# A four-layer graph network on one core: who makes the outputs of rounds 3 and 7, and where the small products stand

## The diff under test

In rounds 3 and 7 ScalarE makes the outputs of both groups of the last pair: A's behind its scaling of the next A, B's behind its scaling of the next B. In round 3 the output is a product with a column, four operations, in place of one wide product on VectorE; in round 7 A's output takes the form that B's had. On VectorE the small products of the last pair (reciprocal, scale, and in round 7 the shift) move to between the scans of A and B. The tile `e_nb` gets a second buffer. Round 0 keeps its order.

```diff
-            def normed_b(k):
-
-                wait(act, "e_shift", k)
-                wait_dma(act, put_e[1], 7 * PAIRS + k, LOAD)
+            def alone_out(r, k, b):
+
+                wait(act, "e_scl3" if r == 3 else "e_shift", 2 * k + b)
+                wait_dma(act, put_e[b], r * PAIRS + k, LOAD)
                 for j in range(J):
-                    i = f(e_out[1][:, j, :], e2[1][:, j, :], ACT.Identity,
-                          bias=e_nb[:, j:j + 1], scale=e_sc[1][:, j:j + 1])
+                    if r == 3:
+                        i = f(e_out[b][:, j, :], e2[b][:, j, :], ACT.Copy, scale=e_sc[b][:, j:j + 1])
+                    else:
+                        i = f(e_out[b][:, j, :], e2[b][:, j, :], ACT.Identity,
+                              bias=e_nb[b][:, j:j + 1], scale=e_sc[b][:, j:j + 1])
                 i.then_inc(s["e_rdy"], 1)
...
                     edge_1(A)
-                    if r == 7 and part.before():
-                        normed_b(k - 1)
+                    if part.before():
+                        alone_out(r, k - 1, A)
                     edge_1(B)
+                    if part.before():
+                        alone_out(r, k - 1, B)
                     edge_2(r, k, A)
                     edge_2(r, k, B)
...
-                v.tensor_tensor(e_sc[b][:, :], e_rs[b][:, :], cols({0: "dv1", 3: "c3", 7: "f7"}[r], g),
-                                ALU.mult).then_inc(s["e_vv"], 1)
-                wait_dma(dve, put_e[b], K, LOAD)
-                dve.wait_ge(s["e_vv"], 2 * nth + 2)
-                if r == 7 and b == 0:
-                    normed(e_out[b], e2[b], e_mv[b], e_sc[b]).then_inc(s["e_rdy"], 1)
-                elif r == 7:
-                    v.scalar_tensor_tensor(out=e_nb[:, :], in0=e_mv[b][:, :, 0], scalar=-1.0,
+                scaled = v.tensor_tensor(e_sc[b][:, :], e_rs[b][:, :],
+                                         cols({0: "dv1", 3: "c3", 7: "f7"}[r], g), ALU.mult)
+                if r == 3:
+                    scaled.then_inc(s["e_scl3"], 1)
+                    return
+                scaled.then_inc(s["e_vv"], 1)
+                dve.wait_ge(s["e_vv"], vv + 2)
+                if r == 7:
+                    v.scalar_tensor_tensor(out=e_nb[b][:, :], in0=e_mv[b][:, :, 0], scalar=-1.0,
                                            in1=e_sc[b][:, :], op0=ALU.mult, op1=ALU.mult
                                            ).then_inc(s["e_shift"], 1)
-                else:
-                    v.tensor_tensor(e_out[b][:, :, :], e2[b][:, :, :], bc(e_sc[b][:, :]), ALU.mult
-                                    ).then_inc(s["e_rdy"], 1)
+                    return
+                wait_dma(dve, put_e[b], K, LOAD)
+                v.tensor_tensor(e_out[b][:, :, :], e2[b][:, :, :], bc(e_sc[b][:, :]), ALU.mult
+                                ).then_inc(s["e_rdy"], 1)
...
                     scan(A)
+                    for b in range(2):
+                        if not isinstance(k, int):
+                            edge_rows_2(r, k - 1, b)
                     scan(B)
-                    for b in range(2):
-                        if r in ALONE and not isinstance(k, int):
-                            edge_rows_2(r, k - 1, b)
                     edge_rows_1(A)
                     edge_rows_1(B)
```

More of the change, by code:

```diff
@@ L210, in gnn_kernel @@
         e_sc = pair_of("e_sc", [P, J])
-        e_nb = sb("e_nb", [P, J])
+        e_nb = pair_of("e_nb", [P, J])
         e_out_all = pair_of("e_out", [128, J, D])
@@ L246, in gnn_kernel @@
             "u_step z_step z_step2 u_step2 u_var u_std u_scl x_out_rdy loc1_ps loc1_sb loc2_ps loc2_sb v_rdy "
-            "e_T e_self_T e_dT_sb scan self_add e_rows e_mean e_ps_free e_var e_std e_rdy e_shift e_w e_vv "
+            "e_T e_self_T e_dT_sb scan self_add e_rows e_mean e_ps_free e_var e_std e_rdy e_shift e_scl3 e_w e_vv "
             "step0 step3 step7 step8 root_T root_cut root_put root_in lane_set diag "
@@ L1243, in finish @@
                 late(Parts(r, PAIRS - 1 + (DRAIN if r == 6 else 0)))
-                if r == 7:
-                    normed_b(PAIRS - 1)
+                if r in ALONE:
+                    alone_out(r, PAIRS - 1, 0)
+                    alone_out(r, PAIRS - 1, 1)
                 radial(r)
@@ L1531, in edge_rows_2 @@
                 v.reciprocal(e_rs[b][:, :], e_sd[b][:, :]).then_inc(s["e_vv"], 1)
-                dve.wait_ge(s["e_vv"], 2 * nth + 1)
+                vv = {0: 2 * g, 3: 4 * PAIRS + g, 7: 6 * PAIRS + 2 * g}[r]
+                dve.wait_ge(s["e_vv"], vv + 1)
                 if r == 0:
                     wait(dve, "cnt_inv", k)
-                v.tensor_tensor(e_sc[b][:, :], e_rs[b][:, :], cols({0: "dv1", 3: "c3", 7: "f7"}[r], g),
-                                ALU.mult).then_inc(s["e_vv"], 1)
-                wait_dma(dve, put_e[b], K, LOAD)
-                dve.wait_ge(s["e_vv"], 2 * nth + 2)
-                if r == 7 and b == 0:
-                    normed(e_out[b], e2[b], e_mv[b], e_sc[b]).then_inc(s["e_rdy"], 1)
-                elif r == 7:
-                    v.scalar_tensor_tensor(out=e_nb[:, :], in0=e_mv[b][:, :, 0], scalar=-1.0,
+                scaled = v.tensor_tensor(e_sc[b][:, :], e_rs[b][:, :],
[7 more added lines that the diff above has]
+                    v.scalar_tensor_tensor(out=e_nb[b][:, :], in0=e_mv[b][:, :, 0], scalar=-1.0,
                                            in1=e_sc[b][:, :], op0=ALU.mult, op1=ALU.mult
                                            ).then_inc(s["e_shift"], 1)
-                else:
-                    v.tensor_tensor(e_out[b][:, :, :], e2[b][:, :, :], bc(e_sc[b][:, :]), ALU.mult
-                                    ).then_inc(s["e_rdy"], 1)
+                    return
+                wait_dma(dve, put_e[b], K, LOAD)
+                v.tensor_tensor(e_out[b][:, :, :], e2[b][:, :, :], bc(e_sc[b][:, :]), ALU.mult
+                                ).then_inc(s["e_rdy"], 1)
             def body0(k):
@@ L1850, in result @@
                     wait_dma(dve, put_fin[b], k - 1, 16 * J)
-                    dve.wait_ge(s["e_vv"], 12 * PAIRS + g + 1)
+                    dve.wait_ge(s["e_vv"], 10 * PAIRS + g + 1)
                     normed(e_out[b], e2[b], e_mv[b], e_rs[b]).then_inc(s["e_rdy"], 1)
```

## The program it belongs to

```python
x = _layernorm(x + _L0_gnn_ref(x, W, b, src, dst, 100000))     # mean of neighbours, one linear layer
x = _layernorm(x + _L1_gnn_ref(edge_index, x))                 # three sums with norm dinv[src]*dinv[dst], averaged
x = _layernorm(x + _L2_gnn_ref(x, W1, b1, W2, b2, W3, b3, edge_index))   # three GCN layers, one more propagate, leaky_relu
x = _layernorm(x + _L3_gnn_ref(x, edge_attr, edge_weight, src, dst, ...))   # radial weights, messages, two output maps

def _lgconv(x, src, dst, norm, n):
    return jax.ops.segment_sum(x[src] * norm[:, None], dst, num_segments=n)
```

## The kernel as it stood

| | before |
|---|---|
| profiled execution | 4007.15 us |
| span of its trace | 4005.3 us |
| VectorE busy | 3044.4 us (76%) |
| TensorE busy | 2824.9 us (71%) |
| GpSimd busy | 2225.8 us (56%) |
| ScalarE busy | 2083.0 us (52%) |
| DMA, mean | 151 GB/s |
| first and last e_v of round 3 | 1480.5 and 1842.7 us |
| first and last e_v of round 7 | 3145.4 and 3468.1 us |

### Profiler output for the unedited kernel

One profiled execution on the slowest core, in us unless ns is written; L12 is line 12 of the kernel. 1 busy time (PEld: TensorE's weight loads), 2 busy tenths in 40 slices (PEclk: granted clock), 3 DMA queues, 4 the chain that ended last, 5 costly groups with the idle time before them and its releaser, 6 DMA issues.

```text
span 4005.3 us, 79256 instructions
## 1 busy us (share of the span) xinstructions
PE 2824.9 (71%) x16452; PEld 2201.1 (55%) x16452; DVE 3044.4 (76%) x10179; ACT 2083.0 (52%) x5343; POOL 2225.8 (56%) x2217
## 2 busy tenths in 40 slices
PE   3677768888888862326999899989999332366665
PEld 3666666666566642224776676767677222245454
DVE  6888784777678967775888588877888788676776
ACT  1111125777689961214787677777777555311111
POOL 4777764444355645552555355544554556477776
PEclk9887778999999985556999999999999655577777
DMA  4455447999887879995555555555555566433332
GB/s 97 137 146 138 135 120 154 228 230 238 200 157 153 153 145 166 180 172 146 166 162 169 141 159 165 161 151 146 168 161 159 138 151 158 115 100 99 98 98 78
DMA packets 839621, 604.85 MB, mean 151 GB/s; under 512 B 90945, under 2 KB 754161, under 8 KB 839456
## 3 DMA queue, kind: packets, MB, share of 16 engines
q1 hardware_dynamic: 769136, 461.46, 40.4%
q0 software_dynamic: 70400, 142.50, 21.1%
HBM read 348.97 MB, written 256.46 MB: 151 GB/s over the span
## 4 chain that ended last, share of the span: by engine, by line
DVE 32%; issue 18%; POOL 12%; PE 11%; ACT 9%; DMA 8%; SPq 6%; DVEq 2%; ACTq 1%; POOLq 0%
DVE run L1608 6%; SPq L303 5%; POOL g_src L641 5%; POOL out_dram L696 4%; DVE u_st L1509 4%; DVE v_sb L1652 3%; DVE v_sb L1649 3%; DMA loc<-table 3%; POOL g_dst L641 2%; PE ps_e L815 2%; DVE z_st L1509 2%; DMA table<-loc 2%; ACT e_out L1045 2%; DVE u_mv L1512 2%; ACT x_out L1045 2%
## 5 line engine op out<-in xcount | busy, mean ns | idle before, releaser
L641 POOL DMA_INDIRECT g_src<-table,index_slot_or_local x1000 | 992.4, 992 | 922.6 <-PE ps_e L718 534.3
L641 POOL DMA_INDIRECT g_src<-table,index_slot_or_zero x600 | 617.6, 1029 | 617.7 <-PE ps_e L718 226.0
L1608 DVE TENSOR_TENSOR_SCAN run<-mask,run,ps_e 128x500 f32<-128x500 f32 (+1 forms) x250 | 313.2, 1253 | 241.5 <-PE ps_e L718 213.7
L1045 ACT ACTIVATE x_out<-v_sb,u_nb,u_rs 125x128 f32<-125x128 f32 x1000 | 413.0, 502 | 0.0
L723 PE MATMUL ps_r<-ident,run 128*125 128x128 f32 x400 | 92.5, 369 | 364.2 <-DVE run L1608 364.1
L863 PE MATMUL ps_h<-x2T,w_gcn 128*128 128x500 f32 x500 | 265.6, 613 | 95.7 <-ACT x2T L1045 48.5
L723 PEld LDWEIGHTS ps_r<-ident,run 128*125 128x125 f32 x400 | 73.4, 252 | 413.0 <-DVE run L1608 401.3
L874 PE MATMUL ps_h<-h1T,w_gcn 128*128 128x500 f32 x500 | 258.7, 599 | 53.8 <-ACT h1T L1045 29.0
L729 PEld LDWEIGHTS ps_h<-w_gcn,h2T 128*125 128x125 f32 x2000 | 257.8, 190 | 68.3 <-issue 63.4
L718 PE MATMUL ps_e<-ident,g_src 125*128 125x125 f32 x1200 | 216.5, 311 | 108.9 <-DMA g_src<-table,index_slot_or_local 80.5
L729 PEld LDWEIGHTS ps_z<-w_sage_self,xT 128*125 128x125 f32 x2000 | 254.9, 191 | 37.1 <-issue 34.5
(11 more groups left out here) (283 smaller groups left out, 7455.0 us busy)
## 6 DMA issues: line engine op xcount, KB each, us to landing
table<-e_out SPq DMA_DIRECT2D x400, 224.0 KB
g_dst<-table SPq DMA_DIRECT2D x300, 224.0 KB
x_in<-in_x_dram SPq DMA_DIRECT2D x200, 224.0 KB
out_dram<-x_out SPq DMA_DIRECT2D x200, 224.0 KB
table<-loc SPq DMA_DIRECT2D x150, 224.0 KB
loc<-table SPq DMA_DIRECT2D x150, 224.0 KB
g_src<-table,index_slot_or_local POOLq DMA_INDIRECT x1000
work<-in_dst_ext_dram SPq DMA_DIRECT2D x50, 250.5 KB
```

Of the source, the lines that this page charges most:

```text
L641: pool.indirect_dma_start(out=dst[:, j, :], out_offset=None, in_=src, in_offset=bass.IndirectOffsetOnAxis(ap=index[:, j:j + 1], axis=0)).t ...
L1045: return nc.scalar.activation(out_, in_, func, bias=bias, scale=scale)
L1608: v.tensor_tensor_scan(run[b][:, :], mask[:, bass.ds(g * C, C)], ps[e_bank(r, b)][:, 0:C], run[1 - b][:, C - 1:C], ALU.mult, ALU.add).then ...
```

## Forecast, written ahead of the run

The prediction took transfers to pace round 3 and, after the change, a ring through ScalarE's outputs, store and loads to pace round 7 instead of VectorE. 4006 - 5 + 43 = 4044 us, range 4002 to 4066.

## Measured

The kernel now needs 1.3% more time.

The changed kernel takes 4053.04 us (median of 4 runs, 4044.92 to 4062.72) against 4002.67 us for the kernel before beside it: ratio 1.0126, 95% interval 1.0104 to 1.0148, slower by some 50 us. The profiled execution took 4054.42 us, its span is 4052.6 us.

What follows compares the result with a forecast made beforehand.

Steps and rivals of the forecast that it cites:

- VectorE sets the pace of round 7 before, and the loads have slack: Round 7 before the change: VectorE paces it at 13.14 us scan to scan; ScalarE waits 2.53 us for late VectorE.
- the 7.2 us: Round 7: time from B's output, over its store and the loads behind it, to ScalarE's next scaling of g_dst.
- a ring of 15.3 us a pair: Round 7 after: four sweeps, two outputs of 1.65 us and 7.2 us follow in order, 2.2 us above 13.14.
- SyncE holds the loads behind the store: Round 7: SyncE issues the next pair's loads, all but one, only behind the store of B's output.
- 43 us for round 7: Round 7 grows by 43 us: 2.2 us over 24 pairs, 52 us, reduced for less crowded transfers.
- Some 1 us a pair to be had from VectorE: Round 7: A's normalising, 1.11 us, leaves VectorE; alone this would give back about 1 us a pair, 25 us in all.
- Minus 5 us for round 3: Round 3: moving the wide scaling off VectorE mostly frees time to wait for the same transfers; estimated gain 5 us.

## Review

### Why the prediction was right, and where a step of it missed

The main cause of the 50 us is a ring in round 7 through ScalarE, SyncE and the DMA. SyncE issues the loads for a later pair only behind the store of group B's output, and ScalarE's first work on that pair needs those loads. Before, ScalarE made only B's output, between the two groups' scalings, and VectorE set the pace at 13.3 us a pair on average. Now ScalarE works through A's scalings, A's output, B's scalings and B's output in one run, and the store and the loads come behind all of it. Round 7 grew from 322.7 to 361.9 us, 39.2 us. With nothing changed but SyncE's order there, loads ahead of the store, round 7 fell to 301.1 us and the kernel to 3992.57 us; with nothing changed but B's output ahead of B's scalings, round 7 took 306.4 us and the kernel 3997.52 us. The other 11 us or so come with round 3 (last step below).

- **VectorE sets the pace of round 7 before, and the loads have slack: right.** Turning the loads ahead of the stores there in the kernel before left it at 4002.1 us (4002.46 us beside it), though ScalarE's 10.5 us of waits for loads vanished.
- **With the change ScalarE's four scalings, its two outputs and the 7.2 us from B's output over store and loads to the next scaling add up to a ring of 15.3 us a pair: right, and slightly too long.** In the trace two neighbouring pairs took 15.21 and 14.76 us, and all pairs behind the first 15.0 us on average. ScalarE's run was 7.86 us (3323.58 to 3331.44) for the 8.1 us summed, and from B's output to the next scaling passed 7.18 us on average.
- **SyncE holds the loads behind the store: right.** They start at 3332.90 us, 0.40 us behind the end of its stores, though both groups' buffers had been read by 3329.90. The Trainium skill says on "DMA: Bandwidth & Descriptors", section "Anatomy of one DMA — SWDGE (gpsimd) path", that DMA engines do not wait on semaphores and that any semaphore wait happens on the issuing sequencer before dispatch. The trace agrees for SyncE's transfers: the wait for ScalarE's outputs in round 7 of the kernel after, 184.0 us in 44 waits, is SyncE's own.
- **43 us for round 7: right in mechanism, 39.2 us measured, and the size in part by luck.** The sum had been 24 times 2.2 us, 52 us, and 9 us were taken off because the 7.2 us should shrink with less crowded transfers. They did not: 7.18 us on average, where it was 7.06 before. The 52 us were too large for other reasons: the pace before was read from one pair of 13.14 us where the average is 13.3, the ring is 15.0 us and not 15.3, and the first pair stands outside it.
- **Some 1 us a pair to be had from VectorE: right in sign, but hidden by the ring.** Where the loads stood ahead of the stores, round 7 took 301.1 us, 21.6 us less than before the change; 25 us had been counted. The small products did not fit into the 0.24 us between the scans, as the step had it: the gap is 1.27 us in the kernel after.
- **Minus 5 us for round 3: wrong; it cost about 11 us.** The step was that of VectorE's freed time most would be waited away and a little kept. The first half holds: VectorE was busy 32.0 us less and waited 37.6 us more for its loads. But nothing came back, and something was lost. With the change in round 3 alone the kernel took 4020.17 us, 4002.46 us beside it, ratio 1.0046 (1.0026 to 1.0066). With the outputs returned to VectorE and only the small products moved, the ratio was 1.0011 (1.0 to 1.0022). So making round 3's outputs on ScalarE costs. The size shows where round 7's difference in the trace is taken from the difference of the medians: 11.2 us are left in the changed kernel, 11.7 with the loads ahead of the stores in round 7, 11.4 with B's output ahead of B's scalings, and 15.0 with the change in round 3 alone. One part of it is seen: at the end of the round the last two outputs hold ScalarE for 2.45 us, so that its first operation of the next stretch starts 4.37 us behind the round's last e_v (the operation that ends a group's statistics), where it was 1.80 us before the change and, with the outputs returned to VectorE, is 1.80 us again.

What stays open is the rest of round 3's loss. From round 3's last e_v to round 7's first, the five kernels that make round 3's outputs on ScalarE take 1306.0 to 1308.9 us and the three that do not 1302.7 to 1304.2; that is 2 to 6 us of it, the 2.6 us of ScalarE's later start among them. Within round 3 single executions scatter too much to show the rest: it took 357.2 to 364.2 us with ScalarE's outputs, and 358.4 and 362.2 without; the two kernels run on another chip took 358.8 with and 353.3 without, and even the work ahead of round 3, the same in all, took 1470.8 to 1490.9 us. Putting the next loads of A between the two stores of round 3 gave a ratio of 1.003 (1.0018 to 1.0042), which does not part the store order from the crowded transfers.

That the total came out within 9 us of the 4044 us forecast is owed in part to errors that work against each other: the 4006 us it started from were 3.3 us above the later median of 4002.67, round 7 was taken 3.8 us too dear, and round 3 some 16 us too cheap.

### What to carry to other kernels

Before an output is moved from a busy engine to an idle one, follow what waits behind that output: here a store, and behind the store, in the same queue, the loads that let the idle engine begin again. Add up that ring with the new work in it and set it against the pace of the engine that was relieved. If the ring is the longer one, issue the loads ahead of the store or make the output earlier in the engine's order: either was enough here to turn 4053 us into less than 4000 us. Against the kernel before, only the first is a clear gain, and a small one: ratio 0.9974 (0.9956 to 0.9992) for the loads ahead, 0.9989 (0.997 to 1.0007) for the earlier output.

### What the runs showed that was not expected

- The idle time of an engine that is off the path is not by itself room for more work: ScalarE had 49.3 us of waits for VectorE's shift in 300 us of round 7, 23 waits, which looked like room for A's output (1.63 us a pair). The work fitted, as the 301.1 us with the loads ahead of the stores show; what did not fit was that the next loads waited for its end.
- ScalarE's output of a 125x128 tile takes 478 ns with a column as scale and a column as bias, and 413 ns with a column as scale alone (median of 200 each, round 7 and round 3); four of them follow each other in 1.63 and 1.28 us. On VectorE the whole 125x512 product of round 3 takes 0.69 us. The Trainium skill, "ScalarE: Activation LUTs", section "What ACT_TABLE_LOAD costs", gives 186 ns and 0.833 ns an element, and about 93 ns more for each column operand. By it 128 elements would take, as an estimate, 479 and 386 ns; the trace agrees for the first and is 27 ns above the second.
- The stretch of edge weights behind round 3 runs mostly on TensorE, and its clock differs between executions. In the changed kernel the granted clock was 0.51 (nearly all at the lower level, 1.2 GHz) from 1850 to 1856 us, with TensorE busy 5.04 us; 1.00 (the upper level, 2.4 GHz) from 1856 to 1872, with TensorE busy 11.92 us of the last 13; and 0.55 from 1875 to 1888. With the loads of round 3 between its stores it held 1.00 from 1850 to 1875. There round 4's first xdT, VectorE's first sum, came 36.7 us behind round 3's last e_v, and 42.0 us in the changed kernel, though ScalarE began equally late (4.36 and 4.37 us). So one profiled execution doesn't settle some 5 us.
- A round whose transfers are nearly full (share 0.92 over round 3 in both kernels) swallowed 32.0 us of VectorE's work without a trace of gain.
